# A pre-norm decoder on 8 cores: cross attentions with maxima in units of two heads, layer norm folded behind the query projection, GpSimd's binary weights in pieces

### What is the reference?

```python
def layernorm(x): return (x - mean(x)) / sqrt(var(x) + 1e-5)      # over 128 features, no gain
x = x + causal_diff_attn(layernorm(x), Wqkv, Wproj, lambdas)      # a0: 32 query heads, 8 kv heads of 8
x = x + cross_attn0(layernorm(x), ctx, Wq, bq, Wk, bk, Wv, bv, Wo, bo)   # c0: 16 heads of 8
x = x + ffn0(layernorm(x), binarize(w1), b1, binarize(w2), b2)    # f1: 128-512-128, gelu
x = x + hyperbolic_attn(layernorm(x), Wq, Wk, Wv, Wo)             # a1: 16 heads, exp and log maps
x = x + cross_attn1(layernorm(x), ctx, Wq, bq, Wk, bk, Wv, bv, W1, b1, W2, b2)  # c1
x = x + swiglu(layernorm(x), w_gate, w_up, w_down)                # f2
# x: (8, 256, 128), ctx: (8, 512, 96), float32
# cross_attn0: scores clipped to +-10000, and if any probability of the whole batch is NaN,
# all of them are 1/512
# binarize(w) = mean(|w|, axis=1) * sign(w)
# hyperbolic_attn ends with an exp map: cosh(n), sinh(n) * v / n of the norm n of a token's output
```

### What does the change do?

- Cross attentions: 8 units of two heads (4 fills each) in place of 4 units of four heads; one turn of maxima for each unit; the first step stands 3 fills behind its unit's last maximum in place of 3.5.
- Norms of both cross attentions: no xn. The residual itself is transposed and projected. The mean is folded into the query weights (each column of them minus its mean over the rows, from a matmul with ones, once for each block, `centre_pe` and `centre_dve`), and 1/sd and the bias are applied to the projected queries by one scalar_tensor_tensor for each tile, which takes the place of the two bias matmuls. The split of the queries works tile by tile from SBUF.
- An activation of one column loads ScalarE's Exp table behind the query stacks.
- The Gram matmuls move: 8 into the first block's tail, 47 between query projection and stacks. Filler matmuls: 3 of 256 columns behind each of the first 7 fills, none ahead of c0's norm, 5 in place of 8 ahead of f1's.
- GpSimd's last three operations on f1's weights (1024 columns) are cut in four pieces of 256, done behind the splits of units 1 to 4 of c0.
- The last group of value products of a cross attention has a bank of its own, and the group before the last is turned later; the flag sums come at fill 20.
- The exp map of the hyperbolic block: squares on ScalarE from PSUM, the polynomial of sinh in a shorter form and ahead of the wait for exp, a predicated copy as selection.
- The late weights' loads wait for the two loads of all inputs.

```diff
-WARM = dict(a0=25, a1=18, c1=8)
+WARM = dict(a0=25, a1=18, c1=6)
 STACK_BANK = (1, 2, 3, 0)
-GRAMS = (11, 4)
-NORM_WARM = dict(c0=8, f1=8, a1=10, c1=8, f2=8)
+GRAMS = (8, 47)
+NORM_WARM = dict(f1=5, a1=10, c1=8, f2=8)
 PIECE = 256
...
     c.has_max = kind != "hyper"
-    c.units = 4 if c.has_max else 0
-    c.unit_heads = c.heads // 4
+    c.units = dict(causal=4, cross=8, hyper=0)[kind]
+    c.unit_heads = c.heads // max(c.units, 1)
     c.unit_cols = c.unit_heads * TILES
-    c.unit_steps = c.steps // 4
-    c.unit_fills = 6 if kind == "causal" else 8
-    c.fills = 4 * c.unit_fills if c.has_max else 0
-    c.lead = 6 if kind == "causal" else 3.5
+    c.unit_steps = c.unit_heads // c.hps
+    c.unit_fills = 6 if kind == "causal" else 4
+    c.fills = c.units * c.unit_fills
+    c.lead = 6 if kind == "causal" else 3
     c.turn_lag = 0.6
     c.pool_splits = kind == "cross"
-    c.turn_at = 2.4 if c.pool_splits else 1.2
-    c.turns = 8 if kind == "cross" else c.units
+    c.turn_at = 2.2 if c.pool_splits else 1.2
     c.stack_groups = 4 if kind == "hyper" else 0
...
-def turn_key(c, i):
-    u, half = divmod(i, c.turns // c.units)
-    return c.unit_fills * (u + 1) + c.turn_at + half
+def turn_key(c, u):
+    return c.unit_fills * (u + 1) + c.turn_at
 def product_steps(c):
...
     products += [(first + kt, g, (kt,)) for kt in range(c.key_tiles)]
-    turns.append((first + c.key_tiles, g))
+    turns.append((first + c.key_tiles + (3.5 if g == c.groups - 2 else 0), g))
 else:
...
+def av_bank(c, g):
+    last = c.kind == "cross" and g == c.groups - 1
+    return bank(4 if last else 6)[:, (g % 2) * S:(g % 2 + 1) * S]
 def pair_of(h):
...
 def maxima_at(u, part):
-    return nat[:, 0, 0:QH, STACK + part].rearrange("p (t h) -> p h t", t=TILES)[:, 4 * u:4 * u + 4, :]
+    return nat[:, 0, 0:QH, STACK + part].rearrange("p (t h) -> p h t", t=TILES)[:, 2 * u:2 * u + 2, :]
 def split_pair_max(eng, op, A, c, u, count):
...
         n = base + r
+        x = xn
+        if r == 0 and k == "f1":
+            centre_pe(1, w_c1, "late")
         if r == 0:
             keep_warm(0, NORM_WARM.get(k, 0))
-        pe.wait_ge(N["xn"], TILES * (n + 1))
+        if k == "c0":
+            pe.wait_ge(tail_a0["add"], n + 1)
+            x = x_gen if r else x_res
+        else:
+            pe.wait_ge(N["xn"], TILES * (n + 1))
+            x = x_res if k == "c1" else xn
         for j in range(TILES):
-            last = nc.tensor.transpose(bank(7)[:, j * P:(j + 1) * P], xn[:, j, :], ident)
+            last = nc.tensor.transpose(bank(7)[:, j * P:(j + 1) * P], x[:, j, :], ident)
         last.then_inc(N["tp"], 1)
...
+    def centre_pe(i, w, loaded_by):
+        pe.wait_ge(ld[loaded_by], 16 * 3)
+        pe.wait_ge(ini["ones"], 1)
+        pe.wait_ge(ini["rows"], 1)
+        nc.tensor.matmul(bank(3 + 2 * i)[:, 0:D], ones[:, :], w[:, 0:D], start=True, stop=True)
+        nc.tensor.matmul(bank(3 + 2 * i)[:, D:2 * D], ones[:, :], bias_diag[:, i, :].rearrange("p (d h) -> p h d", d=HD),
+                         start=True, stop=True).then_inc(centre["sum"], 1)
     def project_query(k, r=0):
-        w, b = (w_c0 if k == "c0" else w_c1)[:, 0:D], bias_diag[:, 0 if k == "c0" else 1, :]
+        i = 0 if k == "c0" else 1
+        pe.wait_ge(centre["w"], 2 * (i + 1))
+        w = w_q[:, i, :].rearrange("p (d h) -> p h d", d=HD)
         for j in range(TILES):
-            o = bank(0)[:, j * P:(j + 1) * P]
-            nc.tensor.matmul(o, xT[:, j * P:(j + 1) * P], w.rearrange("p (d h) -> p h d", d=HD), start=True, stop=False)
-            last = nc.tensor.matmul(o, ones[:, :], b.rearrange("p (d h) -> p h d", d=HD), start=False, stop=True)
+            last = nc.tensor.matmul(bank(0)[:, j * P:(j + 1) * P], xT[:, j * P:(j + 1) * P], w, start=True, stop=True)
         last.then_inc(query[k]["mm"], 1)
     def stacks_pe(k, r=0):
         J = query[k]
-        pe.wait_ge(J["rep"], r + 1)
+        pe.wait_ge(J["h"], 3 * (r + 1))
         pe.wait_ge(J["l"], r + 1)
...
     def value_products(k, g, kts):
         c = cfg[k]
-        av = bank(6)[:, (g % 2) * S:(g % 2 + 1) * S]
+        av = av_bank(c, g)
         for kt in kts:
...
                 score_fill(k, i, P if r == 0 else STACK).then_inc(A["s_mm"], 1)
-                if k == "c0":
-                    grams_pe(GRAMS[0] + GRAMS[1] * i, GRAMS[1])
-                if k == "c1" and i < c.unit_fills + c.lead:
-                    keep_warm(6, 2 if i >= c.unit_fills else 1)
+                if k in ("c0", "c1") and r == 0 and i < c.unit_fills + c.lead:
+                    for _ in range(3):
+                        nc.tensor.matmul(bank(7)[:, 0:S], identb[:, :], mask_qk[:, 0:2, :].rearrange("p a b -> p (a b)"),
+                                         start=True, stop=True)
             elif what == "batch":
...
             elif what == "max_turn":
-                pe.wait_ge(A["m_split"], 4 * (u0 + i * c.units // c.turns + 1))
+                pe.wait_ge(A["m_split"], 4 * (u0 + i + 1))
...
             return
+        if k == "a0" and r == 0:
+            pe.wait_ge(ld["weights"], 16 * 3)
+            grams_pe(0, GRAMS[0])
         wt = dict(a0=wa0[:, W_A0["proj"]:W_A0["proj"] + D], c0=w_c0[:, D:2 * D], a1=w_h[:, 3, :])[k]
...
         if k == "a0":
+            if r == 0:
+                centre_pe(0, w_c0, "weights")
...
     norm_pe("c0")
-    pe.wait_ge(ld["weights"], 16 * 3)
     pe.wait_ge(ini["rows"], 1)
     project_query("c0")
-    grams_pe(0, GRAMS[0])
+    grams_pe(*GRAMS)
     stacks_pe("c0")
...
     def split_query_act(k, r=0):
         J, o = query[k], slots(0, "q", 3, 2)
-        act.wait_ge(J["mm"], r + 1)
-        nc.scalar.activation(slots(0, "q", 0), by_chunk(bank(0), "q"), ACT.Copy).then_inc(J["h"], 1)
-        act.wait_ge(J["h"], r + 1)
-        nc.scalar.activation(o, slots(0, "q", 0).unsqueeze(2).broadcast_to([P, QH, 2, HD]), ACT.Copy).then_inc(J["rep"], 1)
+        for j in range(TILES):
+            act.wait_ge(J["f"], TILES * r + j + 1)
+            nc.scalar.activation(nat[:, 0, 16 * j:16 * j + 16, 0:HD], f_q[:, j, :].rearrange("p (h d) -> p h d", d=HD),
+                                 ACT.Copy).then_inc(J["h"], 1)
+        act.wait_ge(J["h"], 3 * r + 2)
+        nc.scalar.activation(o, slots(0, "q", 0).unsqueeze(2).broadcast_to([P, QH, 2, HD]), ACT.Copy).then_inc(J["h"], 1)
         for b, at in enumerate(STACK_BANK):
...
             nc.scalar.activation(qc[:, b * 512:(b + 1) * 512], bank(at), ACT.Copy).then_inc(J["ev"], 1)
+        if k == "c0" and r == 0:
+            act.wait_ge(flag_of["gram"], 1)
+            nc.scalar.activation(diag[:, :, :].rearrange("p a n -> p (a n)"), bank(6)[:, 0:S], ACT.Copy)\
+                .then_inc(flag_of["gram"], 1)
+        if r == 0:
+            nc.scalar.activation(eps_col[:, 3:4], eps_col[:, 0:1], ACT.Exp)
     def ctx_keys_act(i, k):
...
             if what == "maxima":
-                if k == "c0" and i == 0:
-                    act.wait_ge(flag_of["gram"], 1)
-                    nc.scalar.activation(diag[:, :, :].rearrange("p a n -> p (a n)"), bank(6)[:, 0:S], ACT.Copy)\
-                        .then_inc(flag_of["gram"], 1)
-                act.wait_ge(A["m_tp"], u0 * c.turns // c.units + i + 1)
+                act.wait_ge(A["m_tp"], u0 + i + 1)
                 nc.scalar.activation(qc[:, i * S:(i + 1) * S], bank(7)[:, S:2 * S], ACT.Copy).then_inc(A["m_ev"], 1)
...
     def hyper_out_act():
+        T, base = tail["a1"]
+        act.wait_ge(T["mm"], base + 1)
+        nc.scalar.activation(sq[:, :, :].rearrange("p j n -> p (j n)"), bank(1)[:, 0:S], ACT.Square).then_inc(hyp["e"], 1)
         for i, (fn, o, s, bias) in enumerate(((ACT.Sqrt, 2, 1, 0.0), (ACT.Exp, 4, 3, 0.0),
...
         n = base + r
+        if k == "c1":
+            dve.wait_ge(N["xn"], TILES * (n + 1))
         for j in range(TILES):
...
         dve.wait_ge(N["own"], 3 * n + 3)
-        for j in range(TILES):
+        for j in range(TILES if k not in ("c0", "c1") else 0):
             ins = nc.vector.tensor_scalar(xn[:, j, :], x[:, j, :], mv[:, j, 0:1], rs[:, j:j + 1], ALU.subtract, ALU.mult)
...
     def split_query_dve(k, r=0):
-        J, x = query[k], rest["a0"][:, 0, :]
-        dve.wait_ge(J["h"], r + 1)
-        nc.vector.tensor_tensor(by_chunk(x, "q"), by_chunk(bank(0), "q"), slots(0, "q", 0), ALU.subtract).then_inc(J["low"], 1)
-        dve.wait_ge(J["low"], 2 * r + 1)
+        J, x = query[k], f_q[:, :, :].rearrange("p j n -> p (j n)")
+        dve.wait_ge(J["mm"], r + 1)
+        for j in range(TILES):
+            nc.vector.scalar_tensor_tensor(f_q[:, j, :], bank(0)[:, j * P:(j + 1) * P], rs[:, j:j + 1],
+                                           bias_q[:, 0 if k == "c0" else 1, :], ALU.mult, ALU.add).then_inc(J["f"], 1)
+        for j in range(TILES):
+            dve.wait_ge(J["h"], 3 * r + j + 1)
+            left = f_q[:, j, :].rearrange("p (h d) -> p h d", d=HD)
```

(112 more changed lines are left out.)

### Where does the old version spend its time?

One profiled execution on the slowest core, in us unless ns is written; L12 is line 12 of the kernel. 1 busy time (PEld: TensorE's weight loads), 2 busy tenths in 40 slices (PEclk: granted clock), 3 DMA queues, 4 the chain that ended last, 5 costly groups with the idle time before them and its releaser, 6 DMA issues.

```text
span 228.9 us, 3913 instructions; the slowest of 8 cores (225.1 to 228.9 us)
## 1 busy us (share of the span) xinstructions
PE 179.8 (79%) x1488; PEld 101.3 (44%) x1488; DVE 121.8 (53%) x327; ACT 130.5 (57%) x201; POOL 73.2 (32%) x151
## 2 busy tenths in 40 slices
PE   7998998889466897988829977895219988978775
PEld 2375675656235653434314753333016244433354
DVE  1357887832463598665114457742862977631132
ACT  7477686546321419667554668785514187677351
POOL 7038886198892011101004001849100110110000
PEclk9999999999975699999997999799857999999999
DMA  6702000259970000000000000029000000000000
GB/s 165 225 11 13 4 6 4 71 122 224 223 208 0 0 0 3 0 0 0 6 11 3 0 0 0 3 77 130 1 0 0 3 0 0 3 0 1 3 0 23
DMA packets 7349, 8.84 MB, mean 39 GB/s; under 512 B 3452, under 2 KB 5116, under 8 KB 7324
## 3 DMA queue, kind: packets, MB, share of 16 engines
q1 hardware_dynamic: 6188, 5.76, 10.6%
q0 software_dynamic: 992, 2.36, 4.8%
q10 hardware_dynamic: 144, 0.39, 0.6%
HBM read 7.48 MB, written 0.98 MB: 37 GB/s over the span
## 4 chain that ended last, share of the span: by engine, by line
PE 59%; DVE 19%; ACT 12%; issue 6%; DMA 2%; ACTq 0%; DVEq 0%
PE ps L624 10%; PE ps L560 6%; PE ps L587 5%; ACT probs L1073 5%; PE ps L464 4%; PE ps L900 4%; PE ps L728 3%; DVE xn L1214 3%; DMA qs<-m_rows 2%; PE ps L763 2%; PE ps L594 2%; PE ps L575 2%; PE ps L598 1%; PE ps L514 1%; PE ps L846 1%
## 5 line engine op out<-in xcount | busy, mean ns | idle before, releaser
L1073 ACT ACTIVATE probs<-ps 128x1024 f32<-128x1024 f32 (+1 forms) x48 | 45.0, 954 | 19.0 <-PE ps L602 9.8
L1301 DVE TENSOR_REDUCE mx<-ps 128x1 f32<-128x512 f32 x64 | 40.3, 683 | 14.5 <-PE ps L560 14.4
L560 PE MATMUL ps<-ks_c,qc 128*128 128x512 bf16 x64 | 23.1, 393 | 1.8 <-ACT probs L1073 0.4
L464 PE MATMUL ps<-mask_qk,identb 128*128 128x512 bf16 x84 | 24.1, 419 | 0.0
L387 POOL CAST nat<-mx 128x8 bf16<-128x8 f32 x8 | 1.8, 226 | 68.1 <-DVE mx L1301 68.1
L1317 DVE RECIPROCAL rden<-ps 128x8 f32<-128x8 f32 x20 | 4.1, 206 | 31.8 <-PE ps L728 31.7
L587 PE MATMUL ps<-qc,ks_c 128*128 128x256 bf16 x128 | 19.3, 273 | 0.9 <-ACT probs L1073 0.9
L624 PE MATMUL ps<-probs,v_c 128*32 128x256 f32 x256 | 19.2, 389 | 0.0
L587 PEld LDWEIGHTS ps<-qc,ks_c 128*128 128x128 bf16 x128 | 11.0, 97 | 8.0 <-issue 4.8
L474 PE MATMUL ps<-wa,xn 128*128 128x128 f32 x12 | 3.0, 340 | 13.8 <-DVE xn L1214 13.3
L464 PEld LDWEIGHTS ps<-mask_qk,identb 128*128 128x128 bf16 x84 | 9.0, 107 | 9.1 <-issue 3.3
(11 more groups left out here) (275 smaller groups left out, 391.7 us busy)
## 6 DMA issues: line engine op xcount, KB each, us to landing
chk<-ctx_all SPq DMA_DIRECT2D x1, 1344.0 KB, 17.8
ks_c<-parts_k_c POOLq DMA_DIRECT2D x8, 128.0 KB, 4.4
chk<-x_all SPq DMA_DIRECT2D x1, 1024.0 KB, 11.1
parts_k_c<-parts_ck POOLq DMA_DIRECT2D x2, 384.0 KB, 3.4
f2w<-w_f SPq DMA_DIRECT2D x1, 576.0 KB, 17.9
f1w<-w_f SPq DMA_DIRECT2D x1, 512.0 KB, 6.2
ks_c<-parts_k_c POOLq DMA_DIRECT2D x8, 64.0 KB, 5.8
wa<-w_a ACTq DMA_DIRECT2D x1, 384.0 KB, 5.2
```

The source lines that it names most:

```text
L464: nc.tensor.matmul(bank(b), identb[:, :], mask_qk[:, :, :].rearrange("p a b -> p (a b)"), start=True, stop=True)
L560: return nc.tensor.matmul(o, pair_of(h)[base:base + n, qt * P:(qt + 1) * P], k_stack[k][base:base + n, h * SC:(h + 1) * SC], start=True, s ...
L1073: nc.scalar.activation(o[:, :, 0:n], slot[:, :, 0:n], ACT.Exp, scale=SCALE, bias=eps_col[:, 2:3] if c.kind == "hyper" else 0.0).then_inc(A ...
L1301: return nc.vector.tensor_reduce(mx[:, f:f + 1], src, AX.X, ALU.max, negate=True)
```

### How long did it take before?

| | before |
|---|---|
| time, median of 3 | 231.19 us (230.89 to 231.36) |
| time of the profiled execution | 230.77 us |
| its span on the slowest core | 228.9 us (cores: 225.1 to 228.9) |
| TensorE matmul busy | 179.8 us, 79% |
| VectorE busy | 121.8 us, 53% |
| ScalarE busy | 130.5 us, 57% |
| GpSimd busy | 73.2 us, 32% |
| mean granted TensorE clock, slowest core | 0.933 |

### What was predicted before the run?

It took the kernel as one long dependent chain, with TensorE setting the pace once the exps run. Terms of -3.9, -5.0, -0.3, -1.5 and -2.2 sum to -12.9 from 231.2, or 218.3; it said 218.5 us, range 215 to 223.

### Did it help?

The edit saved 3.9% of the run time.

| | before | after |
|---|---|---|
| time, median | 231.04 us (229.25 to 231.36, 4 runs) | 220.91 us (220.38 to 222.85, 4 runs) |
| ratio, 95% interval | | 0.9614 (0.9560 to 0.9667) |
| profiled execution, its span on the slowest core | 230.77, 228.9 us | 221.13, 219.3 us |

The change takes 10.1 us off, 3.9%.

The account below looks back on a forecast made before the run.

Parts of the forecast that it names:

- the units: Both cross attentions: units of four maxima and a smaller lead put the first step 4.5 fills, 2.7 us, earlier.
- the table load: Both cross attentions: the 1.28 us Exp table load moves ahead of the first exp.
- GpSimd and the normalising operation: First cross attention's front: the normalising tensor_scalar, 4.28 us beside GpSimd's 1024-wide weight arithmetic, goes away.
- The fronts of the cross attentions: Ahead of the score tiles: first one 4.7 us earlier in the first attention; second attention's front -2.2 us.
- What the attention gives back: Inside each cross attention: about 1 us returns, since the earlier step's fills now lie in TensorE's full stretch.
- the strongest case against: Both attentions: fewer warm matmuls leave TensorE at half clock, time about 238 us; slower was given 0.03.
- The 0.8 us that the sum charged for Gram and centring matmuls: Tail before the first cross attention: these added matmuls cost 0.8 us, making the first front's term -3.9 us.
- Hyperbolic output and feed-forward: Hyperbolic output: six fewer small VectorE operations and a squaring on ScalarE, -1.5 us; feed-forward entry: three fewer warm matmuls, -0.3.
- The weight pieces as a delay to the splits: First cross attention: GpSimd's pieces, some 2 us each between splits of maxima; a late split may cost half a microsecond.

### Why was the prediction right in its total, and which of its steps failed?

The forecast was 218.5 us, 215 to 223, by a sum of -12.9 us. The kernel took 220.91 us, 10.1 us less than before. The fronts, from a residual to the first exp of a cross attention, came out to within 0.2 us; what the attentions behind them give back was sized far too small. The sum also has a slip: for each attention it takes 2.7 us for the units and 1.28 for the table load, gives 1 back and writes 2.5, where its terms make 3.0. By its own terms it would have said 217.3 us. So the total lies inside the range in part by luck.

- **GpSimd and the normalising operation: right, and the main cause.** The forecast set the 4.28 us of the pair of tensor_scalar operations in c0's norm beside GpSimd's 1024-wide weight arithmetic, and had them go away. With only the weights cut into pieces and put between the splits of maxima, the kernel before went from 230.8 to 227.4 us, a third of the whole gain; the pair took 0.60 us. The forecast did not say whether the pieces or the missing xn take the wait away. It is the pieces: with the weights whole again in the kernel after, the wait moved to the next VectorE operations that work from SBUF (a pair of subtractions 2.54 us in place of 0.55, a cast 2.46 in place of 0.43) while one that reads PSUM kept its 0.61 us, and the kernel took 222.56 us. The Trainium skill, "SBUF — State Buffer", section "SBUF: two separate sides", says that VectorE and GpSimd share one pair of SBUF ports as an exclusive lock held for a whole instruction, which VectorE wants in a two-port mode or with two SBUF inputs; by that rule the trace agrees: the blocked operations ended 0.1 to 0.4 us behind GpSimd's.
- **The fronts of the cross attentions: right.** The sum had residual to first exp in c0 8.7 us shorter (4.7 front, 2.7 units, 1.28 table load) and measured was 22.0 to 13.3 us, 8.7 us. In c1 it had 6.2 us (2.2, 2.7, 1.28) and measured was 18.0 to 12.0 us. Inside, two sizes were off and nearly cancel. The table load was put at 1.28 us; with the early loads left out of the kernel after (223.08 us) the first exp came only 0.54 us later, since the load then lies beside score matmuls. Cutting the units, counted at 2.7 us, brought the first exp 3.3 us forward when it was done alone in the kernel before. Leaving xn and bias matmuls out shows as 2.1 us in c1's front, but was not run alone; in c0 1.3 us of it are hidden behind the row of 47 Gram matmuls: with 28 of them moved into the fills, residual to first exp was 12.0 us, and the kernel took 220.75 us, not to be told from 220.91.
- **What the attention gives back: the step that failed.** The forecast had "about 1 us returns" in each, because TensorE's full stretch takes up the fills that no longer run ahead. Measured from first exp to last output turn: +1.9 us in c1 and +5.6 us in c0. In c1 the mechanism was right and the size was not: 23 of 32 fills run behind the first exp where 17 did, six more where the forecast counted 4.5, and TensorE is busy for 25.5 us there, 23.5 before, while its idle time stays at 4.3 to 4.4 us. This is read from the traces; no run separates it. With the units alone in the kernel before, the first exps came 3.3 us earlier and the stretches behind grew by 3.1 and 2.4 us, filler matmuls among them; the time was 230.37 against 230.8 us, ratio 0.9971 (0.9941 to 1.0001). In c0 the forecast read past one line of the change: the eight VectorE operations of the safety flag moved from behind the last maximum to behind fill 20, in the middle of the stream of maxima. They hold VectorE for 3.0 us and TensorE for 2.75 us. With that line alone put back, the stretch took 30.9 in place of 33.7 us and the kernel 218.95 us. The place is dear only together with GpSimd's pieces, which slow two of the flag's operations and lengthen the hole: with the weights whole and the flag at fill 20, the hole was 1.8 us and the stretch took 31.2 us.
- **TensorE's clock: the strongest case against did not come, another did.** It was that fewer filler matmuls would leave TensorE at half clock into both attentions. Both began at full clock on every core, and in c0's front the granted clock was 0.79 in place of 0.63 (slowest cores, residual to first score tile). Which of the missing wait, the Gram matmuls and the centring matmuls holds it up there was not separated; with the weight pieces alone it was already at full when the stacks ran. The 0.8 us that the sum charged for Gram and centring matmuls in the tail ahead were not found: the tail took 4.3 us against 5.2, and 4.3 to 5.3 in other kernels with the same program up to there. But the hole that the flag left brought the clock down inside the attention, to half for 3.4 us on five of eight cores, and those took 33.7 to 33.8 us where the other three took 32.2. With the flag put back, or with the hole at 1.8 us, no core fell there.
- **Hyperbolic output and feed-forward: right.** Forecast -1.5 and -0.3 us, measured -1.4 and -0.1 us, read from the stretches.
- **The weight pieces as a delay to the splits: not seen.** Half a microsecond was allowed for. With the pieces alone c0's attention took 28.15 us, as before.

The cause in one sentence: the gain is the two fronts (14.7 us), of which GpSimd's collision was the largest part measured by itself (3.4 us of the total), and it is 10 us and not 13 since the attentions take 7.5 us back, 1.9 us in c1 for the TensorE work that an earlier first exp leaves behind it, and 5.6 us in c0, half of it (2.8 us) by the flag's new place beside GpSimd's pieces.

### What carries over to other kernels?

An operation that takes many times what its twin takes elsewhere in the same trace is most likely a wait; look at what the neighbour engine does in that window, and move the neighbour's work rather than the operation, since the next operation of the same kind inherits the wait. An earlier start of a pipeline is not all gain: what no longer runs ahead of it runs inside it, so count that work at the price of the engine that is full there (six fills here, 2 us of TensorE) before counting the lead. And a small side job put in the middle of a stream can cost its full length and more, so read a diff for the jobs that change place too, and for what runs beside them on a neighbour engine.

### What was not expected of the hardware?

- VectorE operations from SBUF beside a GpSimd tensor_tensor: a pair of tensor_scalar 4.28 us (0.60 free), a pair of subtractions 2.54 (0.55), a cast 2.46 (0.43), one-column operations 0.57 and 0.77 (0.22). Operations of the same window that read PSUM kept their time.
- A TensorE hole of 2.75 us between full stretches was followed by a granted half clock (1.2 GHz) for 3.4 us on five cores and by none on three, with the same program; with part of the matmuls ahead of it moved, seven cores had it, two for 6.8 us; with the early table load left out, all eight for 3.4 us. A hole of 1.8 us at the same place was followed by it on none of eight.
- An ACT_TABLE_LOAD took 1.28 us; without the early loads it started 0.01 us behind ScalarE's last operation, and the exp 0.01 us behind it. The Trainium skill, "ScalarE: Activation LUTs", section "What ACT_TABLE_LOAD costs", has the same 1283 ns for the load and a drain of about 1380 ns on top; no such drain shows around this load, and the measurement decides.
